# Weighing one step later and behind each step's scores, with o copied between two exponentials

### What is the reference?

```python
# x: (4, 1024, 128); 16 heads of 8; then a mixture of 2 shared and 8 routed experts, hidden 512
attn = jnp.einsum('bnhd,bmhd->bnmh', q, k) * scale
w = jax.nn.softmax(attn, axis=2)
y = jnp.einsum('bnmh,bmhd->bnhd', w, v).reshape(B, T, D)
x = x + y
...
x = x + ffn(_layernorm(x))      # rmsnorm, 10 experts in gelu, top 2 of 8 routed by their gates
```

### What was edited?

The first tile is weighed in step 6 rather than 5, every tile stands behind the step's scores and shifted scores, one more tile is left over for after the steps, and the copy of `o` moves one step later and behind the first exponential of the step.

```diff
-WEIGH_FROM = STEPS + 1
-LAST_TILES = (2, 1, 2)
+WEIGH_FROM = STEPS + 2
+LAST_TILES = (3, 1, 2)
...
-COPY_O_AT = WEIGH_FROM + TILES - 1
+COPY_O_BEHIND = WEIGH_FROM + TILES - 1
...
             for s in range(STEPS * UNITS):
                 u, d = divmod(s, STEPS)
-                if s >= COPY_O_AT and (s - COPY_O_AT) % (2 * STEPS) == 0:
-                    copy_o((s - COPY_O_AT) // (2 * STEPS))
                 for a in range(2):
...
                     held(A(probs[:, u % PROBS_RING, 2 * d + a, :], ring[m % 3][:, :], ACT.Exp, scale=SCALE), s2_full, m + 1
                          ).then_inc(exp_done, 1)
+                    if a == 0 and s >= COPY_O_BEHIND and (s - COPY_O_BEHIND) % (2 * STEPS) == 0:
+                        copy_o((s - COPY_O_BEHIND) // (2 * STEPS))
...
             for s in range(STEPS * UNITS):
-
-                tiles = range(weighed(s), weighed(s + 1))
-                ahead = [i for i in tiles if i % TILES == TILES - 1]
-                for i in ahead:
-                    weigh(i)
                 if s + LEAD < STEPS * UNITS:
                     scores(s + LEAD)
...
-                for i in tiles:
-                    if i not in ahead:
-                        weigh(i)
+                for i in range(weighed(s), weighed(s + 1)):
+                    weigh(i)
```

### What did one profiled run look like?

One profiled execution on the slowest core, in us unless ns is written; L12 is line 12 of the kernel. 1 busy time (PEld: TensorE's weight loads), 2 busy tenths in 40 slices (PEclk: granted clock), 3 DMA queues, 4 the chain that ended last, 5 costly groups with the idle time before them and its releaser, 6 DMA issues.

```text
span 193.1 us, 4324 instructions; the slowest of 8 cores (190.9 to 193.1 us)
## 1 busy us (share of the span) xinstructions
PE 181.1 (94%) x1425; PEld 103.2 (53%) x1425; DVE 153.0 (79%) x292; ACT 135.6 (70%) x288; POOL 90.9 (47%) x179
## 2 busy tenths in 40 slices
PE   6599999999999999999999989998999999999993
PEld 2255222233333333333333325877999988889992
DVE  1759799998998989898996734687977986396994
ACT  3137543978888888878887796775779698765870
POOL 7379666776655656666655800004223310043630
PEclk9969888888888888888888888888888888888999
DMA  5899702242222414230000000007000004100001
GB/s 117 259 313 302 241 13 58 58 126 62 61 60 65 115 23 125 75 109 0 4 0 5 0 0 5 0 2 220 0 0 3 3 2 149 70 0 3 0 25 30
DMA packets 18077, 13.07 MB, mean 68 GB/s; under 512 B 9896, under 2 KB 14088, under 8 KB 18056
## 3 DMA queue, kind: packets, MB, share of 16 engines
q1 hardware_dynamic: 18056, 12.80, 24.4%
HBM read 10.72 MB, written 2.05 MB: 66 GB/s over the span
## 4 chain that ended last, share of the span: by engine, by line
PE 73%; DVE 12%; ACT 6%; issue 4%; DMA 3%; POOL 1%; POOLq 0%; SPq 0%; DVEq 0%; ACTq 0%
PE o_ps L1128 22%; PE slot L1096 9%; PE ring L1112 8%; DVE halfmax L770 6%; PE slot L1170 5%; PE slot L1173 5%; PE slot L1172 5%; PE ring L1225 5%; PE ring L1227 4%; PE ring L1228 4%; ACT probs L645 3%; DMA x_res<-x 3%; ACT hid L654 2%; PE ring L1075 1%; PE slot L1136 1%
## 5 line engine op out<-in xcount | busy, mean ns | idle before, releaser
L770 DVE TENSOR_REDUCE halfmax<-slot 128x2 f32<-128x1024 f32 x64 | 76.6, 1222 | 7.6 <-PE slot L1096 5.4
L645 ACT ACTIVATE probs<-ring 128x512 f32<-128x512 f32 x128 | 68.7, 595 | 18.8 <-PE ring L1112 18.5
L1128 PE MATMUL o_ps<-probs,vst 128*32 128x256 f32 x512 | 45.0, 443 | 0.4
L946 DVE TENSOR_TENSOR hid_low<-hid,hid_high 128x256 fp32r<-128x256 f32 (+1 forms) x68 | 37.0, 567 | 10.0 <-ACT hid_high L659 9.9
L654 ACT ACTIVATE hid<-slot,given 128x256 f32<-128x256 f32 (+1 forms) x68 | 32.3, 516 | 13.7 <-PE slot L1173 13.3
L1112 PE MATMUL ring<-stacks 64*128 64x256 bf16 x256 | 30.2, 302 | 2.3 <-ACT probs L645 2.3
L517 POOL TENSOR_SCALAR negmax<-halfmax 128x1 f32<-128x1 f32 x64 | 17.6, 288 | 23.2 <-DVE halfmax L770 23.0
L1096 PE MATMUL slot<-stacks 64*128 64x512 bf16 x128 | 28.0, 434 | 0.4
L549 POOL TENSOR_TENSOR acc<-acc,gated 128x256 f32<-128x256 f32 (+1 forms) x11 | 10.4, 942 | 29.2 <-DVE gated L969 29.2
L1225 PE MATMUL ring<-hid_high,w_high 128*128 128x256 f32 (+1 forms) x68 | 22.6, 333 | 1.2 <-DVE hid_low L946 1.2
L659 ACT CAST hid_high<-hid 128x256 fp32r<-128x256 f32 (+1 forms) x55 | 23.3, 460 | 0.0
(11 more groups left out here) (150 smaller groups left out, 231.6 us busy)
## 6 DMA issues: line engine op xcount, KB each, us to landing
w_raw<-w SPq DMA_DIRECT2D x20, 256.0 KB, 5.2
stacks<-scr SPq DMA_DIRECT2D x12, 144.0 KB
gate_in<-gates_scr SPq DMA_DIRECT2D x2, 640.0 KB, 5.1
stacks<-mparts SPq DMA_DIRECT2D x64, 0.5 KB, 2.0
picks_in<-picks SPq DMA_DIRECT2D x1, 768.0 KB, 8.2
gate_in<-gates_scr SPq DMA_DIRECT2D x2, 384.0 KB, 4.7
scr<-k_parts SPq DMA_DIRECT2D x1, 576.0 KB, 3.9
x_res<-x SPq DMA_DIRECT2D x2, 256.0 KB, 4.2
```

Source lines behind the costliest of these rows:

```text
L645: held(A(probs[:, u % PROBS_RING, 2 * d + a, :], ring[m % 3][:, :], ACT.Exp, scale=SCALE), s2_full, m + 1).then_inc(exp_done, 1)
L770: held(V.tensor_reduce(halfmax[:, u % MAX_RING, :, tile, of_keys], slots[n % SLOTS][:, :, :], AX.X, ALU.max, negate=True), s1_full, n + 1) ...
L946: ins = V.tensor_tensor(hid_low[:, n % 2, k, 0:size], hid[:, n % 2, k, 0:size], hid_high[:, n % 2, k, 0:size].bitcast(F32), ALU.subtract). ...
L1128: last = mm(o_ps[VCOLS * h:VCOLS * (h + 1), 0:QUERIES], vst[:, c, head, :], probs[:, u % PROBS_RING, c // 2 * 2 + a, at], start=(c == 0), ...
```

### How fast was the old version?

| what | before |
|---|---|
| time, median of 3 (lowest to highest) | 193.46 us (193.41 to 194.09) |
| time of the profiled execution | 194.61 us |
| its span on the slowest core (all: 190.9 to 193.1) | 193.1 us |
| TensorE busy | 181.1 us (94%) |
| VectorE busy | 153.0 us (79%) |
| ScalarE busy | 135.6 us (70%) |
| share of TensorE in the chain of waits | 73% |
| granted TensorE clock, mean of the slowest core | 0.835 of full |

### What happened to the run time?

The kernel now needs 1.1% less time.

The changed kernel takes 191.32 us (median of 4 runs, 191.13 to 191.81) against 193.44 us (193.41 to 194.09) for the kernel before: 2.1 us less, a ratio of 0.9886 with a 95% interval of 0.9844 to 0.9927. Its profiled execution took 191.13 us. In some executions a part of the cores was granted another TensorE clock than the rest; ratios, here and in the experiments, leave such executions out (one of the four runs of the changed kernel).

What follows compares the result with a forecast made beforehand. TensorE was taken to bound the steady steps at 1.30 us each. Quads 1.45 + start 0.3 - tail 0.67 + last steps 0.1 = 1.2 us less, 192.3 us; stated forecast 192.2 us, range 190.9 to 193.4 us.

Steps and rivals of the forecast that it cites:

- the wait at each quad's end: At a quad's end, a step without weighing leaves an exponential uncovered: 0.45 us lost per quad, restored cover helps six quads.
- the late copy: Between ScalarE's exponentials, the copy makes the next step's exponential 0.26 us late; shifted scores lose about 0.2 us per quad.
- The prediction's own other branch: If the copy between exponentials cost TensorE nothing, the quads would give 2.7 us and the time would be 191.0 us.
- The start: The moved first tile leaves a step where weighing stood behind 1.08 us of exponentials: 0.3 us won.
- The tail: After the steps, TensorE runs left-over tiles without waiting, so one more costs 0.67 us.
- The last steps: In the final steps, where ScalarE is the limit, the seventh quad gains 0.1 us.
- The way to the other side: The copy between exponentials delays the ring by 0.7 us per quad; six quads lose 1.5 us, time 195.2 us.

### Why was the prediction right, and where it was off?

The forecast was 192.2 us, 1.2 less than before, most likely faster by over 0.5%. Measured were 191.32 us, 2.1 less: the direction and the place were right, the gain was 1.8 times as large.

**The main cause: the wait at each quad's end, now covered.** The prediction put the loss of each quad's end (a quad is eight tiles that add up in one bank) down to a step with no tile behind its shifted scores. That held. This is the timeline of the kernel before at the first quad's end, TensorE and the exponentials:

```profile
45.78 1.26 PE L1128 MATMUL o_ps<-probs,vst 128*32 128x256 f32 x16
...
47.23 0.44 PE L1112 MATMUL ring<-stacks 64*128 64x256 bf16 x4
...
47.70 2.09 ACT L645 ACTIVATE probs<-ring 128x512 f32<-128x512 f32 x4 [0.23 <-PE ring L1112]
47.76 0.30 PE L1112 MATMUL ring<-stacks 64*128 64x256 bf16 x1
...
48.35 0.43 PE L1112 MATMUL ring<-stacks 64*128 64x256 bf16 x3 [0.29 <-ACT probs L645]
```

Two tiles were weighed in a row (x16); the following shifted scores (47.23) had no tile behind them, so the next shifted scores (47.76) ran into an exponential that had only just begun (47.70), and three steps took 4.36 instead of 3.90 us: 0.46 us, six times, 2.8 us. In the changed kernel all the steps around a quad's end last 1.30 to 1.32 us. The steps in which scores still run (6 to 53) went from 65.13 to 62.86 us, and that is nearly the whole outcome: what the change moved elsewhere adds up to 0.04 us. With the later start alone the wait stayed: 0.30 us before the shifted scores, three steps 0.34 us too long, at five of the six quads.

**The step that failed: the late copy was priced at 0.2 us per quad, and costs 0.02.** The prediction reckoned that the copy between the exponentials makes the next step's exponential about 0.26 us late, and that the shifted scores after it, "which take its bank just in time", lose about 0.2 us. ScalarE does run late, as the timeline of the changed kernel shows around its first copy (ScalarE, and TensorE with its weight loads, PEld):

```profile
45.45 1.08 ACT L643 ACTIVATE probs<-ring 128x512 f32<-128x512 f32 x2 [0.21 <-PE ring L1112]
...
46.28 0.44 PE L1112 MATMUL ring<-stacks 64*128 64x256 bf16 x4
...
46.75 0.60 ACT L643 ACTIVATE probs<-ring 128x512 f32<-128x512 f32 x1 [0.21 <-PE ring L1112]
...
47.45 0.37 ACT L623 COPY o_all<-o_ps 128x256 f32<-128x256 f32 x1
...
47.72 2.73 ACT L643 ACTIVATE probs<-ring 128x512 f32<-128x512 f32 x5
...
48.65 0.36 PEld L1112 LDWEIGHTS ring<-stacks 64*128 64x128 bf16 x4
...
48.90 0.44 PE L1112 MATMUL ring<-stacks 64*128 64x256 bf16 x4
...
50.67 1.08 ACT L643 ACTIVATE probs<-ring 128x512 f32<-128x512 f32 x2 [0.21 <-PE ring L1112]
```

Two things were mis-sized. The first is the delay. The copy did wait 0.1 us for its tile, as estimated, but the exponential behind it starts (47.72) about 0.1 us before the copy ends (47.45 + 0.37 = 47.82). So the next step's exponential, the second of the five, is 0.16 us late and not 0.26. The second is the room. In the plain step ahead, the first exponential is over at 46.05 (45.45 + 0.60), and the shifted scores that take its bank start at 46.28: the bank is free 0.23 us early, and not just in time. Behind the copy that exponential ends at 48.81 (48.21 + 0.60) and the shifted scores run from 48.90, so 0.09 us of the room is left. On all eight cores these numbers are the same within 0.01 us at every quad's end where scores run and no DMA is waited for. The stopped shifted scores of the kernel before ran on about 0.05 us after the end of their exponential (48.35 against 47.70 + 0.60), so an exponential 0.26 us late would have cost some 0.08 us (an estimate from these three numbers), not 0.2. With the sixth exponential ScalarE is back to its 0.21 us of idle time.

What moved was a weight load. These are the loads that wait for the exponential, in the plain step and behind the copy:

```profile
46.10 0.09 PEld L1112 LDWEIGHTS ring<-stacks 64*128 64x128 bf16 x1
```

```profile
48.87 0.09 PEld L1112 LDWEIGHTS ring<-stacks 64*128 64x128 bf16 x1
```

The first starts 0.18 us ahead of the matmuls of its step (46.28), the second 0.03 us (48.90), and the matmuls keep their time. The Trainium skill, "TensorE: Matmul & The Clock Gate", Part 2, says that weight loads are pulled ahead of running matmuls while the matmuls stay in order; the trace agrees, with the load at 48.65 starting 0.25 us before its matmul. The prediction's own other branch, a late copy that costs TensorE nothing, put the quads at 2.7 us and the time at 191.0; 191.32 was measured.

**What the forecast left out: a DMA that lands 0.3 to 0.75 us late on seven cores.** The covered waits would give 2.76 us, steps 6 to 53 gave 2.27. Most of the difference is step 21, 1.31 to 2.05 us on the eight cores. It waits for a stack (the operands of one pair of heads) whose load is issued some 6 us before its use; before the change the wait at that quad's end, in the same step, hid this on seven cores of eight. With the later stacks loaded one unit (four steps) earlier, the step lasted 1.30 us on all cores and steps 6 to 53 took 62.43 us; the time of that kernel, 191.78 and 192.28 us, doesn't show the gain.

**The start: 0.3 us forecast, 0.35 measured** (step 5 from 1.46 to 1.11 us).

**The tail: a tile of 0.67 us forecast, 0.52 measured.** The left-over tiles run in a row, and there a tile costs less: three took 1.72 us, four take 2.24 us. The last steps, given 0.1 us, gave 0.21.

**The way to the other side**, a delay of the ring by 0.7 us per quad, did not come; but its two waits exist where the design is halved. With the new order and the old start the first tile waited for the exponential behind the copy (0.43 us at each of six quads), and from step 5 to the first expert only 0.18 us was won instead of 2.31. With the copy at the next step's head the tile waited for the copy (0.30 us at each of five quads, 0.9 us lost from step 5 to the first expert). The later start and the place of the copy look like bookkeeping, and the new order doesn't win its gain without them.

Added up, by means over the cores: 0.35 at the start, 2.27 in the steps, 0.21 in the last steps, less 0.52 in the tail, make 2.3 us; the runs show 2.1. That the sum of the prediction came near owes something to luck: its late copy, at 1.2 us for six quads, was too dear by about 1.1, and the DMA that it left out took 0.4 to 0.5 us back.

### What carries over to other kernels?

In a loop where engine A makes, B transforms and A takes up again, look for the one iteration in which A's filler work is missing or moved: two pieces in a row in one place mean none in the next, and the latency shows there alone. When you close such a hole, count the distance of each dependence in iterations; a side job on B, such as a copy out of a bank, shifts B for several iterations, and costs nothing only if each reader has more room than the shift: here the shifted scores had 0.23 us for a shift of 0.16, and the next quad's first tile a whole step. Then look for transfers that were in time by less than what you saved.

### What did the runs show of the hardware?

- **Instructions in a row on ScalarE overlap by about 0.1 us.** One exponential lasts 0.60 us, but two took 1.08, four 2.09 and five 2.73 us, and the one behind the copy began 0.1 us before the copy ended. So a step of 1.30 us leaves 0.21 us idle, and from two such idle times ScalarE works off the 0.37 us of the copy.
- **A tile in a row with another costs 0.52 us, behind other matmuls 0.67 us,** at a granted clock of 0.81. So weighing two in a row saved 0.15 us per quad and lost 0.46 net by the wait it caused.
- **The granted TensorE clock differed between cores of one die.** With the later start alone, the profiled execution had cores 0 and 1 at 0.99 and 1.00 and cores 2 and 3 at 0.84, and the same split on the other die. From 40 to 120 us core 1 was at 1.00 (the 2.4 GHz level), core 2 at 0.81, between the two levels; TensorE was busy for 94% of that time on core 1 and 97% on core 2. Their spans were 175.0 and 191.6 us. The kernel's time is that of the slow cores.

The windows of that execution, core 1 and then core 2 (busy us and instructions of PE, PEld, DVE, ACT and POOL, then the granted clock, the DMA share and GB/s):

```profile
60.00:80.00 20.00, 19.27 (x246) 7.48 (x246) 19.73 (x19) 19.19 (x38) 14.22 (x35) 1.00 0.42 107
```

```profile
60.00:80.00 20.00, 19.68 (x215) 6.89 (x215) 18.55 (x16) 16.85 (x32) 12.91 (x30) 0.81 0.40 96
```

In the same 20 us core 1 runs 246 matmuls and core 2 runs 215. What decides which core is granted which clock stays open here.
